# A layer of feed-forward, gated recurrence, feed-forward: the mixer's first products placed behind the first pass, and alpha squared on GpSimd

### Which function is being tuned?

```
x = x + 0.5 * ffn(layernorm(x))
x = x + mixer(layernorm(x))
x = x + 0.5 * ffn(layernorm(x))

ffn:   relu(x @ w1 + b1) @ w2 + b2                 # 1024 -> 4096 -> 1024
mixer: gate, xa = split(x @ w_in.T)
       xc    = causal depthwise convolution of 4 taps (xa) + b_conv
       forget, inp = split(xc @ w_gates.T + b_gates)
       alpha = exp(-8 * softplus(forget_base) * sigmoid(forget))
       beta  = sqrt(1 - alpha**2 + 1e-6)
       h[t]  = alpha[t] * h[t-1] + beta * sigmoid(inp) * xc
       out   = (gelu(gate) * h) @ w_out.T
```

### What does the change do?

- The sums of weight blocks get three buffers for the second sum instead of two, and the planner's pace for raw pieces goes from 3.3 to 3.2 us, its slack from 2.5 to 1.8 us.
- The mixer's first products follow the last product of the first feed-forward. The statistics of the last pass's two tiles go in ahead of products 2 and 9; the first 16 products use six banks. The first load of the mixer's input is issued ahead of the last pass's stores, and some buffers of the first round lie elsewhere.
- The second tile's output products of round 6 go behind the gates of round 7. The squares and sums for the second feed-forward are put into the pump at the last eight output products, and its first tile is loaded once the recurrence has finished that half.
- Alpha squared is made by GpSimd in its program's order, between the stores and loads of each round; ScalarE keeps the Sqrt.
- The last pass's outputs are stored by SyncE's queue in 8 pieces of 512 KB, in the order in which they are finished.

The diff, cut:

```diff
     def raw_s2(q):
-        return sg_t[:].rearrange("p a b -> p (a b)").bitcast(F32)[:, q % 2 * 256:q % 2 * 256 + 256]
+        return sg_t[:].rearrange("p a b -> p (a b)").bitcast(F32)[:, q % 3 * 256:q % 3 * 256 + 256]
...
     def xa_buf(n):
+        if NXA1 <= n < NXA:
+            o = 8192 + (n - NXA1) * XAW
+            return hflat[:, o:o + XAW]
         n %= NXA
...
         products("gate", m, halves(m, 0), 1)
-        if m:
+        if 0 < m < MP - 1:
             products("out", m - 1, halves(m - 1, 4), 1)
+        elif m:
+            products("out", m - 1, halves(m - 1, 4), 1, (0,))
         products("gates", m, halves(m, 2, 3), 2)
+    products("out", MP - 2, halves(MP - 2, 4), 1, (1,))
     products("out", MP - 1, halves(MP - 1, 4), 1)
...
     mat = {key: n for n, key in enumerate(mlist)}
+    bank_of = [n % 6 if n < 16 else n % 8 for n in range(len(mlist))]
+    in_bank, lies = {}, {}
+    for n, b in enumerate(bank_of):
+        if b in lies:
+            in_bank[n] = lies[b]
+        lies[b] = n
+    LAST_MID = [(0, NPAIR - 1, n, "mid") for n in range(2)]
+    MID_AT = {2: LAST_MID[0], 9: LAST_MID[1]}
...
                     pe.wait_ge(m_in[it % MRING].sem, m_in[it % MRING].at(it))
-                if n < 8:
+                if n in MID_AT:
+                    stats(MID_AT[n])
+                if n not in in_bank:
...
                             pe.wait_ge(xadd.sem, xadd.at(key))
-                    if moment.new("pe", ((0, NPAIR - 1, 1, "mid"), 2)):
-                        pe.wait_ge(moment.sem, moment.at(((0, NPAIR - 1, 1, "mid"), 2)))
+                    if bank_of[n] > 5 and moment.new("pe", (LAST_MID[1], 2)):
+                        pe.wait_ge(moment.sem, moment.at((LAST_MID[1], 2)))
                 else:
-                    t, key = taken(n - 8)
+                    t, key = taken(in_bank[n])
                     if t.new("pe", key):
...
             first = max(at_slot[0][freed[former[i]]] + 1 for i in raw_pieces(q))
-        t = max(t + 3.3, begins[first])
+        t = max(t + 3.2, begins[first])
         casts[q] = first
-        while casts[q] < used[top] and begins[casts[q]] < t + 2.5:
+        while casts[q] < used[top] and begins[casts[q]] < t + 1.8:
             casts[q] += 1
...
                         ve.wait_ge(mprod.sem, mprod.at(mat["gates", m - 1, 1, KC - 1, 1]))
+                if s * KC + c == 15 and not m:
+                    for j in range(3):
+                        i = max(n for n in range(NT * KC) if n % 3 == j)
+                        if xn_out[j].new("ve", i):
+                            ve.wait_ge(xn_out[j].sem, xn_out[j].at(i))
                 ve.tensor_scalar(xcs, xa[:, 1:1 + TS], wcf_t[:, c * 4:c * 4 + 1],
...
                     yield from pump.until(mix, (m, s, KC - 1))
+                    if (m, s, c) == (MP - 1, 1, 0):
+                        pump.add(norm_in(1, 0))
                     if mprod.new("ve", n):
...
                     xs = xo_t[:, s, c, :]
-                    ve.tensor_tensor(xs, xs, ps[n % 8][:], ALU.add).then_inc(madd.sem, madd.mark((m, s, c)))
+                    ve.tensor_tensor(xs, xs, ps[bank_of[n]][:], ALU.add).then_inc(madd.sem, madd.mark((m, s, c)))
                     took = 0.7
...
                 yield "slot"
+            passed.update((1, 0, n, "in") for n in range(2))
             yield from pump.finish()
...
                     yield 0
-                if (c >= 2 or s or m) and scaled.new("sc", old):
-                    sc.wait_ge(scaled.sem, scaled.at(old))
-                sc.activation(q_t[i], sf_t[:, s, c, :], AF.Square).then_inc(beta.sem, beta.mark((m, s, c, 0)))
-                if beta.new("sc", (m, s, c, 0)):
-                    sc.wait_ge(beta.sem, beta.at((m, s, c, 0)))
+                if alpha2.new("sc", (m, s, c)):
+                    sc.wait_ge(alpha2.sem, alpha2.at((m, s, c)))
                 sc.activation(q_t[i], q_t[i], AF.Sqrt, scale=-1.0, bias=one6_t[:, 0:1]).then_inc(
                     beta.sem, beta.mark((m, s, c, 1)))
-                yield 1.4
+                yield 0.75
...
                     sc.wait_ge(mprod.sem, mprod.at(n))
+                if m == 1 and tail.new("sc", mlist[mat["xa", 0, 0, 0, 0] + NXA - 1][1:4]):
+                    sc.wait_ge(tail.sem, tail.at(mlist[mat["xa", 0, 0, 0, 0] + NXA - 1][1:4]))
                 if m >= 2 and mprod.new("sc", mat["out", m - 2, 1, KC - 1, 0]):
                     sc.wait_ge(mprod.sem, mprod.at(mat["out", m - 2, 1, KC - 1, 0]))
-                sc.activation(gg_t[:, m % 2 * 2 + s, c, :], ps[n % 8][:], AF.Gelu).then_inc(
+                sc.activation(gg_t[:, m % 2 * 2 + s, c, :], ps[bank_of[n]][:], AF.Gelu).then_inc(
                     gate.sem, gate.mark((m, s, c)))
...
                 took = 0.0
+                if n in MID_AT:
+                    yield from pump.until(square, (MID_AT[n], KC - 1))
+                    passed.add(MID_AT[n])
                 if what == "xa":
...
                         key = mlist[mat["xa", (i - NXA) // 16, 0, 0, 0] + (i - NXA) % 16][1:4]
+                        yield from pump.until(tail, key)
                         if tail.new("sc", key):
                             sc.wait_ge(tail.sem, tail.at(key))
-                    if n < NXA:
+                    if NXA + NXA1 <= i < 2 * NXA:
...
                         sc.wait_ge(mprod.sem, mprod.at(n))
-                    sc.activation(xa_buf(i)[:, 4:4 + TS], ps[n % 8][:], AF.Copy).then_inc(
+                    sc.activation(xa_buf(i)[:, 4:4 + TS], ps[bank_of[n]][:], AF.Copy).then_inc(
                         conv_in.sem, conv_in.mark((m, s, c)))
...
                     yield from pump.until(beta, (m, s, KC - 1, 1))
+                    if (m, s) == (MP - 1, 1):
+                        for i in range(2):
+                            pump.add(squares((1, 0, i, "in")))
                 pump.run(1.73 - took)
...
                 gp.wait_ge(wsum.sem, wsum.at((r, "S1")))
-            if r >= 2 and castA.new("gp", (r - 2, "S2")):
-                gp.wait_ge(castA.sem, castA.at((r - 2, "S2")))
+            if r >= 3 and castA.new("gp", (r - 3, "S2")):
+                gp.wait_ge(castA.sem, castA.at((r - 3, "S2")))
             gp.tensor_tensor(raw_s2(r), r21, r11, ALU.subtract).then_inc(wsum.sem, wsum.mark((r, "S2")))
...
             j = buf(0, p)
+            if p == NPAIR - 1:
+                if prod.new("gp", (gid(0, p, 1, True, 7), 6)):
+                    gp.wait_ge(prod.sem, prod.at((gid(0, p, 1, True, 7), 6)))
+                xm_load(0)
             for n in range(2):
...
-        def xo_store(m):
-            for s in range(2):
-                if madd.new("gp", (m, s, KC - 1)):
-                    gp.wait_ge(madd.sem, madd.at((m, s, KC - 1)))
-                gp.dma_start(out=x2_s[mpair[m][s]][:, :], in_=xo_t[:, s, :, :].rearrange("p a b -> p (a b)")).then_inc(
-                    xo_out[s].sem, xo_out[s].mark(m, 16))
-        if prod.new("gp", (gid(0, NPAIR - 1, 1, True, 7), 6)):
-            gp.wait_ge(prod.sem, prod.at((gid(0, NPAIR - 1, 1, True, 7), 6)))
-        xm_load(0)
+        def squares(m, s):
+            for c in range(KC):
+                i = c % 2
+                if decay.new("gp", (m, s, c)):
+                    gp.wait_ge(decay.sem, decay.at((m, s, c)))
+                old = (m, s, c - 2) if c >= 2 else ((m, 0, c + 6) if s else (m - 1, 1, c + 6))
+                if (c >= 2 or s or m) and scaled.new("gp", old):
+                    gp.wait_ge(scaled.sem, scaled.at(old))
+                a = sf_t[:, s, c, :]
+                gp.tensor_tensor(q_t[i], a, a, ALU.mult).then_inc(alpha2.sem, alpha2.mark((m, s, c)))
+        def xo_store(m, s):
+            if madd.new("gp", (m, s, KC - 1)):
+                gp.wait_ge(madd.sem, madd.at((m, s, KC - 1)))
+            gp.dma_start(out=x2_s[mpair[m][s]][:, :], in_=xo_t[:, s, :, :].rearrange("p a b -> p (a b)")).then_inc(
+                xo_out[s].sem, xo_out[s].mark(m, 16))
         if prod.new("gp", (gid(0, NPAIR - 1, 1, False, 3), 6)):
...
                 xm_load(m + 1)
-            if m:
-                xo_store(m - 1)
             xo_load(m)
-        if mix.new("gp", (MP - 1, 1, KC - 1)):
-            gp.wait_ge(mix.sem, mix.at((MP - 1, 1, KC - 1)))
+            for s in range(2) if m < MP - 1 else (1,):
+                squares(m, s)
         for n in range(2):
+            if mix.new("gp", (MP - 1, n, KC - 1)):
+                gp.wait_ge(mix.sem, mix.at((MP - 1, n, KC - 1)))
             for s in range(2):
...
             x_load(1, 0, n)
-        xo_store(MP - 1)
+        for s in range(2):
+            xo_store(MP - 1, s)
         if mprod.new("gp", len(mlist) - 1):
...
+        p = NPAIR - 1
+        for v in range(4):
+            for n in range(2):
+                for c in (2 * v, 2 * v + 1):
+                    key = x_last(1, p, n, c)
+                    if xadd.new("sp", key):
+                        sp.wait_ge(xadd.sem, xadd.at(key))
```

(4 more changed lines are left out.)

### Where does the old version spend its time?

The page is one execution under the profiler, slowest core; times in us unless marked ns, Lnnn a source line. Parts: engine busy times, 40 slices in busy tenths (PEclk is TensorE's granted clock), DMA queues, the critical chain, the costliest instruction groups (busy, mean ns, idle before and its releaser), DMA issues.

```text
span 4872.3 us, 66882 instructions; the slowest of 8 cores (4831.5 to 4872.3 us)
## 1 busy us (share of the span) xinstructions
PE 4348.7 (89%) x19584; PEld 1925.3 (40%) x19584; DVE 3082.9 (63%) x5791; ACT 2360.7 (48%) x3904; POOL 370.2 (8%) x570
## 2 busy tenths in 40 slices
PE   3867999899989999699999999658999999999998
PEld 1323434343433444344444444223444444444443
DVE  7756776675757664566666876564664656646643
ACT  3434444454545444356555555444444554455433
POOL 4651010100000000000000000000000000000000
PEclk9888999999999999899999999879999999999999
DMA  5646675757565555334444443253646556466453
GB/s 173 222 159 201 180 214 171 209 189 194 183 185 195 171 179 187 120 121 138 139 166 164 139 153 105 90 194 121 205 139 231 189 178 213 158 214 210 147 186 141
DMA packets 130335, 836.95 MB, mean 172 GB/s; under 512 B 16576, under 2 KB 16576, under 8 KB 96448
## 3 DMA queue, kind: packets, MB, share of 16 engines
q1 hardware_dynamic: 97632, 591.49, 36.3%
q0 software_dynamic: 32352, 241.19, 16.0%
HBM read 696.31 MB, written 157.29 MB: 175 GB/s over the span
## 4 chain that ended last, share of the span: by engine, by line
PE 74%; DVE 9%; issue 6%; DMA 5%; ACT 5%; POOL 1%; DVEq 0%; ACTq 0%; SPq 0%; POOLq 0%
PE ps L619 45%; PE ps L657 16%; PE ps L616 10%; PE ps L654 2%; DMA stage_t<-wf_s 2%; DVE ln_t L1071 2%; DMA xn_s<-stage_t 1%; DVE xn_t L836 1%; DVE hb_t L1065 1%; DMA xb_t<-wf 1%; DVE ln_t L804 1%; DVE stage_t L754 1%; DVE xn_t L845 1%; PE ps L535 1%; ACT ln_t L1255 0%
## 5 line engine op out<-in xcount | busy, mean ns | idle before, releaser
L619 PE MATMUL ps<-xn_t,stage_t 128*128 128x512 bf16 x5376 | 1491.7, 387 | 197.3 <-DVE xn_t L860 69.9
L619 PE MATMUL ps<-hb_t,stage_t 128*128 128x512 bf16 x6272 | 1521.2, 383 | 56.7 <-POOL stage_t L1515 33.2
L619 PEld LDWEIGHTS ps<-hb_t,stage_t 128*128 128x128 bf16 x6272 | 615.0, 99 | 817.9 <-issue 101.5
L619 PEld LDWEIGHTS ps<-xn_t,stage_t 128*128 128x128 bf16 x5376 | 527.2, 99 | 880.8 <-issue 301.8
L657 PE MATMUL ps<-xn_t,xb_t 128*128 128x512 bf16 x3200 | 785.5, 383 | 47.1 <-ACT hb_t L1383 25.2
L616 PE MATMUL ps<-xn_t,stage_t 128*128 128x512 bf16 x1792 | 691.2, 386 | 0.0
L1332 ACT ACTIVATE hb_t<-ps,b_t 128x512 bf16<-128x512 f32 x768 | 518.0, 685 | 188.9 <-PE ps L616 187.3
L911 DVE TENSOR_TENSOR xb_t<-xb_t,ps 128x512 f32<-128x512 f32 x512 | 344.8, 684 | 377.4 <-ACT ps L1325 256.3
L657 PEld LDWEIGHTS ps<-xn_t,xb_t 128*128 128x128 bf16 x3200 | 315.0, 99 | 433.9 <-issue 64.1
L1314 ACT ACTIVATE ps<-ps 128x512 f32<-128x512 f32 x384 | 226.1, 589 | 512.4 <-PE ps L616 505.6
L949 DVE TENSOR_TENSOR ps<-ps,es_t 128x512 f32<-128x512 f32 x256 | 178.6, 698 | 371.5 <-ACT ps L1325 370.9
(11 more groups left out here) (108 smaller groups left out, 4124.2 us busy)
## 6 DMA issues: line engine op xcount, KB each, us to landing
stage_t<-wf_s SPq DMA_DIRECT2D x480, 896.0 KB, 5.7
xb_t<-wm_s SPq DMA_DIRECT2D x80, 1024.0 KB, 6.4
x_s<-xb_t POOLq DMA_DIRECT2D x32, 1024.0 KB, 10.8
stage_t<-x_s POOLq DMA_DIRECT2D x16, 2048.0 KB, 15.7
x_s<-stage_t POOLq DMA_DIRECT2D x16, 2048.0 KB, 9.6
xb_t<-x_s POOLq DMA_DIRECT2D x32, 1024.0 KB, 19.0
xout<-xb_t POOLq DMA_DIRECT2D x32, 1024.0 KB, 12.2
xb_t<-x POOLq DMA_DIRECT2D x28, 1024.0 KB, 12.5
```

Source lines behind the costliest of these rows:

```text
L619: pe.matmul(bank[:], w, r, start=first, stop=False, skip_group_check=True)
```

### How fast was the old version?

| what | value |
|---|---|
| time, median of 3 runs | 4874.33 us (4850.04 to 4876.65) |
| the profiled execution's time | 4874.15 us |
| its span, slowest core (4) | 4872.3 us |
| TensorE busy (matmuls) | 4348.7 us, 89% |
| VectorE busy | 3082.9 us, 63% |
| ScalarE busy | 2360.7 us, 48% |
| GpSimd busy | 370.2 us, 8% |
| granted TensorE clock, mean of core 4 | 0.956 |
| chain that ended last | TensorE 74%, VectorE 9%, issue 6%, DMA 5%, ScalarE 5% |

### What was predicted before the run?

The prediction took TensorE to bound the kernel over most of its span; first joint 30, second joint 22, opening 14 and tail 7 us sum to 73 us, from 4874 to about 4801; it predicted 4802 us, range 4772 to 4840.

### Faster or slower?

The kernel now needs 1.0% more time.

The changed kernel took 4917.08 and 4916.1 us; the kernel before took 4850.04 to 4876.65 us beside it. The ratio is 1.0105, with a 95% interval of 1.0055 to 1.0155.

A forecast was written before the change was run, and what follows sets the result against it.

The forecast's parts named there:

- The square fits into a pace of 2.85 us per block: Mixer recurrence: alpha squared on GpSimd takes about 1.7 us per 512 columns, relieves ScalarE, costs nothing on the path; counted zero.
- The premise that the time can only move where TensorE stands or crawls: Whole kernel: TensorE bounds most of the span, so time moves only in the opening, the mixer's two joints and the tail.
- The strongest rival that the prediction named: Mixer: squares queued behind stores and loads delay products some 12 us in eight rounds, 96 us, about 4898 us; slower 0.03.
- The chance of 3% for a slower kernel: Whole kernel: probability 0.03 of slower, against 0.90 for faster by over 0.5% and 0.07 for within 0.5%.
- Opening, 14 us by a third buffer: Opening: a third buffer loosens GpSimd's 73.9 us wait for ScalarE's cast; TensorE's schedule and loads also bound it; 14 us saved.
- Tail, 7 us: Last matmul to landed store, 20.6 us: half-sized stores on SyncE's queue should save 7 us.
- First joint (first feed-forward to mixer), 30 us: First feed-forward to mixer: earlier load and products around the statistics let gates begin some 30 us earlier.
- Second joint (mixer to second feed-forward), 22 us: Mixer to second feed-forward: 13.7 us of output products move into the recurrence wait, earlier sums save 8 us; together 22 us.
- The sums didn't start beside the last output products: Second joint: the first tile's sums were to begin beside the last output products, saving another 8 us.

### Why was the prediction wrong?

The main cause of the measured outcome: alpha squared on GpSimd makes VectorE's recurrence slower. With alpha squared alone moved to GpSimd the kernel took 4971 us, 1.9% more than the kernel before; with everything but that move it took 4828 to 4836 us, 0.8% less. The two effects add up to 1.1% more; 4916 to 4917 us is 1.05% more. The prediction priced this part at zero, and that step decided its sign.

1. **The square fits into a pace of 2.85 us per block, so it costs nothing on the path: this step failed.** Only its own duration was looked at, and even that too high: two 256-column pieces at 857 ns gave 1.7 us, and the 512-column square took 1.04 us. What counts is what it does to the engine beside it. The square starts when the multiplication by beta has freed its buffer, which is when VectorE's scan (the recurrence) starts. Of the 128 scans 110 took 2158 ns instead of 1283, VectorE's work between the two feed-forwards rose from 891 to 989 us, and a middle round of the mixer took 154.5 us instead of 143.3. With a GpSimd memset in place of the square, under the same waits, scans stayed at 1283 ns and the kernel took 4821 to 4827 us: the waits were free, the reads were not. The premise that the time can only move where TensorE stands or crawls failed with this step: the loss came in the rounds of the mixer, which TensorE had filled before (50.00 of 50 us busy from 2050 to 2100 us). Nor was there much to win: with the memset, which takes the square off ScalarE without that harm, a middle round took 143.3 us, and with the square on ScalarE 143.4.

2. **The trace of before showed the effect.** In the opening GpSimd makes weight sums, later it makes hardly anything. The same VectorE operations, summed over 0 to 480 us, where GpSimd is busy:

```profile
L804 DVE TENSOR_TENSOR ln_t<-ln_t 128x512 f32<-128x512 f32 (+1 forms) x42 | 35.0, 833 | 2.8 <-ACT ln_t L1255 2.7
...
L836 DVE TENSOR_TENSOR xn_t<-xb_t,ln_t 128x512 bf16<-128x512 f32 x32 | 28.3, 885 | 0.0
L911 DVE TENSOR_TENSOR xb_t<-xb_t,ps 128x512 f32<-128x512 f32 x32 | 21.2, 679 | 23.5 <-PE ps L616 20.6 <-ACT ps L1325 2.9
```

   and over 600 to 1800 us:

```profile
L911 DVE TENSOR_TENSOR xb_t<-xb_t,ps 128x512 f32<-128x512 f32 x173 | 116.6, 684 | 104.5 <-ACT ps L1325 91.4 <-PE ps L616 11.6
L804 DVE TENSOR_TENSOR ln_t<-ln_t 128x512 f32<-128x512 f32 (+1 forms) x154 | 105.6, 686 | 12.1 <-ACT ln_t L1255 12.1
...
L836 DVE TENSOR_TENSOR xn_t<-xb_t,ln_t 128x512 bf16<-128x512 f32 x83 | 56.8, 684 | 0.0
```

   Operations with both operands in SBUF (L804, L836) had means of 833 and 885 ns in the stretch with GpSimd's sums and of 686 and 684 ns in the one without; the one with an operand in PSUM (L911) was at 679 and 684 ns. The means mix two kinds: of the 32 instructions of L836 in the opening, the 14 that overlap a sum of GpSimd took 1146 ns in the mean (up to 1210) and the other 18 took 683. The scan reads both operands from SBUF, and the change put a GpSimd read beside nearly every one. The Trainium skill, page "SBUF — State Buffer", section "Who interferes with whom", has the rule: a VectorE instruction with two SBUF inputs contends with a GpSimd instruction that reads SBUF, not with one that only writes it. The section "SBUF: two separate sides" of that page adds that whichever of the two starts first gets the shared port pair for the whole instruction, and the other blocks. The traces agree: 0.875 us added to the scan by a square that took its usual 1.04 us, none by a memset, none to the operation with an operand in PSUM, and, in the run with an unused square that started 0.10 us behind the scan, the scan at 1283 ns and the square at 2015 ns instead of 1041. One thing is a little off: each wait was 0.15 to 0.2 us shorter than what was left of the other instruction.

3. **The strongest rival that the prediction named had the right size and another mechanism, so the size was luck.** It said that squares held up behind stores and loads in GpSimd's program would cost 12 us in each of eight rounds. The middle round lost 11.2 us, but not through GpSimd's queue: the squares came on time. The link to TensorE is ScalarE's order. Per round TensorE waited 14.4 us for ScalarE's evacuations instead of 3.4, since these stand behind roots that follow the slower recurrence. That link is read from the traces: with an unused square on GpSimd, where no root waits for GpSimd, the same waits were 10.2 us a round and a round took 150.2 us. The chance of 3% for a slower kernel was far too small for the one part of the change with a new engine in a loop of 128 repeats.

4. **Opening, 14 us by a third buffer: about right.** GpSimd's wait for ScalarE's cast fell from 73.9 to 19.3 us, and the first feed-forward ended 16.5 us earlier on the slowest core, 13 us at the median of the eight. The cores of one execution end it up to 43 us apart, and buffer and pace were not tried one without the other.

5. **Tail, 7 us: right way, too small.** From the start of the last matmul to the end it went from 21.2 to 6.3 us, so 14.9 us. The eight last stores, of 512 KB on SyncE's queue, land in 4.0 us (median) where the 32 of 1024 KB from GpSimd took 12.2 in the kernel before. Size and queue were changed together, and no run separates them.

6. **First joint (first feed-forward to mixer), 30 us: right way, too large.** With alpha squared on ScalarE and the rest of the change kept, ScalarE's first Sigmoid table load came 89.6 us after the last matmul of the feed-forward instead of 108.4: 18.8 us gained. The sum left out what ScalarE's evacuations of the first products do to the normalization between them. VectorE's waits for ScalarE's moments and reciprocal deviations grew from 7.1 to 20.1 us, and TensorE stood 11.8 us for the second statistics and 12.8 us for a copy that waits for a convolution. That these 13 us are the missing ones is read from the trace and wasn't tried by itself.

7. **Second joint (mixer to second feed-forward), 22 us: nearly nothing came.** In that kernel, alpha squared on ScalarE and the rest kept, the stretch from the Sigmoid table load of the last round to the second feed-forward was 196.7 us instead of 185.8, with 13.7 us of output products moved into it; and the seven rounds before it were 1000.2 us instead of 1003.3, where the moved products should have taken 13.7 us out. The sums didn't start beside the last output products: VectorE's last addition began at 3160.6 us and its first sum at 3161.2, directly behind it as before: none stands between the additions, though VectorE was idle for 1.04 us ahead of each. Mixer and joints together gained 11.1 us of the 52 forecast. Why the rounds gave back 10.6 us was not tried. The last of the seven took 136.1 us where 13.7 less than 143.4 was due, and in it TensorE has two new waits for a convolution, 2.5 and 3.5 us; the first took 146.1.

The sum without the squares was thus 16.9 (opening) + 11.1 (both joints) + 2.9 (second feed-forward) + 14.7 (tail) = 45.6 us of span against 73, and the squares took 89 us back.

### What carries over to other kernels?

Before work goes to GpSimd, look at what VectorE does at that moment, and not at whether GpSimd has time: a VectorE operation with both operands in SBUF and a GpSimd operation that reads SBUF ran one behind the other here, so most of the GpSimd time landed on VectorE (0.875 of 1.04 us, or 0.58 us where VectorE had started first). Compare one form of instruction between a stretch with GpSimd busy and one without; the trace of before then shows the effect. And follow a slower engine through those that wait for it in order: here VectorE lost the time, ScalarE passed it on, and TensorE stood.

### What did the runs show of the hardware?

- The loss is a wait for the other instruction's end and not a share: of 128 scans in the changed kernel 18 are at 1283 ns and 110 at 2158 to 2161 ns. The 875 ns are most of the square's 1041. With alpha squared alone moved to GpSimd, two scans began 0.31 us behind the square instead of 0.04 us ahead of it and took 1806 ns: 0.35 us less of the square was left, and the delay was 0.35 us shorter.
- The order of start decides who pays, and 0.06 us was enough to turn it. Started 0.04 us behind the scan's recorded start the square is through in 1.04 us and the scan pays; started 0.10 us behind (the unused square), the square takes 2.02 us and the multiplication after the scan pays, 1.28 instead of 0.69 us. The record of a start doesn't show who got the ports; the durations do.
- A GpSimd memset of 128x512 float32, 524 ns, cost the scan beside it nothing in any of 110 cases.
- GpSimd's product of 512 columns took 1041 ns. Its sums of 256 columns to bfloat16 in the opening took 722 ns at the least and 857 in the mean, beside a busy VectorE. Doubling the mean gave 1.7 us, 60% too much, and even the least doubled is 1.44 us: a time from another size and form, read in a contended stretch, doesn't scale.
